# A cross-attention and routed-FFN kernel: one group of four batches for the choice of expert, the loss constant inside the loss matmuls, and a new order of the work

**Trace summary.** How to read it: one execution, slowest core, us unless ns; L and a number is a source line. 1 busy time by engine, 2 the same in 40 slices (tenths; PEclk the granted TensorE clock), 3 DMA queues, 4 the chain that set the end, 5 groups by cost and what they waited for, 6 DMA issues and landing times.

```text
span 89.3 us, 2176 instructions
## 1 busy us (share of the span) xinstructions
PE 83.3 (93%) x637; PEld 75.0 (84%) x637; DVE 68.2 (76%) x226; ACT 61.4 (69%) x184; POOL 46.2 (52%) x79
## 2 busy tenths in 40 slices
PE   5888898999999999999999999999999899999960
PEld 1166895899799979799999999999899799999950
DVE  3331468888949999989877998697997999856580
ACT  2313477667496799769889999949889169896520
POOL 5004492189789968989898658928002603000000
PEclk9999999999999999999999999999999999999999
DMA  1999999999999950000000000280003030330436
GB/s 17 336 303 313 381 354 348 361 362 368 352 347 350 347 186 18 0 0 4 0 0 4 4 7 0 62 176 4 11 0 117 0 117 0 117 117 7 138 121 212
DMA packets 12874, 13.30 MB, mean 149 GB/s; under 512 B 1104, under 2 KB 12416, under 8 KB 12800
## 3 DMA queue, kind: packets, MB, share of 16 engines
q1 hardware_dynamic: 12576, 12.92, 45.9%
q10 hardware_dynamic: 288, 0.26, 0.8%
HBM read 10.53 MB, written 2.10 MB: 141 GB/s over the span
## 4 chain that ended last, share of the span: by engine, by line
PE 58%; ACT 12%; DMA 9%; DVE 7%; SPq 6%; issue 4%; ACTq 2%; DVEq 0%
PE ps_y L937 19%; PE ps_v L937 9%; DMA cw_sb<-in_conv_wT 9%; PE ps_t L937 7%; PE ps_o L937 6%; PE ps_s L937 5%; PE ps_h L937 5%; ACT sq L485 3%; PE ps_z L1046 2%; SPq L188 2%; PE ps_s L1019 2%; DVE stats L641 2%; DVE zs L637 2%; PE ps_z L937 2%; ACTq L421 1%
## 5 line engine op out<-in xcount | busy, mean ns | idle before, releaser
L641 DVE BATCH_NORM_STATS2 stats<-x_sb 128x6 f32<-128x256 f32 x30 | 11.1, 409 | 2.7 <-DMA x_sb<-in_x 2.7
L937 PE MATMUL ps_t<-xs,mc 128*128 128x256 f32 x84 | 11.3, 284 | 0.0
L937 PEld LDWEIGHTS ps_t<-xs,mc 128*128 128x128 f32 x84 | 10.5, 188 | 0.1
L251 POOL TENSOR_TENSOR xs<-xT_sb,xs 128x512 fp32r<-128x512 f32 x6 | 7.8, 1294 | 4.6 <-ACT xs L377 4.6
L937 PE MATMUL ps_v<-wvs,cs 128*128 128x256 f32 x72 | 9.9, 287 | 0.0
L937 PE MATMUL ps_y<-wbs,zs 128*128 128x256 f32 x72 | 9.7, 285 | 0.0
L937 PE MATMUL ps_o<-vs,pts 128*128 128x256 f32 x66 | 9.3, 284 | 0.4 <-issue 0.4
L937 PEld LDWEIGHTS ps_v<-wvs,cs 128*128 128x128 f32 x72 | 9.1, 189 | 0.1
L937 PEld LDWEIGHTS ps_o<-vs,pts 128*128 128x128 f32 x66 | 8.4, 191 | 0.6 <-issue 0.6
L937 PEld LDWEIGHTS ps_y<-wbs,zs 128*128 128x128 f32 x72 | 8.7, 188 | 0.1
L251 POOL TENSOR_TENSOR cs<-cT_sb,cs 128x512 fp32r<-128x512 f32 x6 | 7.8, 1298 | 0.9 <-ACT cs L377 0.9
(11 more groups left out here) (154 smaller groups left out, 219.6 us busy)
## 6 DMA issues: line engine op xcount, KB each, us to landing
xT_sb<-in_xT SPq DMA_DIRECT2D x8, 256.0 KB, 6.9
cT_sb<-in_ctxT SPq DMA_DIRECT2D x8, 256.0 KB, 7.0
x_sb<-in_x SPq DMA_DIRECT2D x8, 256.0 KB, 7.0
cw_sb<-in_conv_wT SPq DMA_DIRECT2D x4, 512.0 KB, 8.1
out<-x_sb SPq DMA_DIRECT2D x7, 256.0 KB, 2.1
up_sb<-in_up_aug SPq DMA_DIRECT2D x2, 260.0 KB, 6.9
dw_sb<-in_down_w SPq DMA_DIRECT2D x1, 512.0 KB, 8.5
ua<-ua SPq DMA_DIRECT2D x1, 512.0 KB, 4.4
```

The costliest lines, as they stand in the source:

```text
L251: g.tensor_tensor(lo, src, raw(hi), ALU.subtract).then_inc(done, 1)
L641: v.bn_stats(stats[:, b % 2, t, :], src[:, b, t, :]).then_inc(st_ok, 1)
L937: return t.matmul(dst, lhsT, rhs, start=start, stop=stop, skip_group_check=True)
```

**Old kernel.**

| | before |
|---|---|
| median of 3 runs | 90.55 us |
| profiled execution: time, span | 91.06 us, 89.3 us |
| TensorE busy | 83.3 us, 93% |
| VectorE busy | 68.2 us, 76% |
| ScalarE busy | 61.4 us, 69% |
| GpSimd busy | 46.2 us, 52% |
| DMA | 13.30 MB, most of it in the first third of the span |

**Reference program.**

```python
# 8 batches of x and ctx, each 256 x 256; E = 8 experts, R = 64
q = layernorm(x) @ w_q; k = ctx @ w_k; v = ctx @ w_v
x = x + softmax(causal(q @ k.T / 16)) @ v
z = layernorm(x)
base = z @ base_W.T + base_b
m1, m2 = z.mean(axis=1), (z * z).mean(axis=1)          # one pair of rows per batch
inv_var = 1 / sigma**2
losses = (m2 @ inv_var.T - 2 * m1 @ (mu * inv_var).T + sum(mu * mu * inv_var)) / D
e = argmin(losses)                                      # one expert per batch
y = (relu(z @ down_W[e] + down_b[e]) @ up_W[e] + up_b[e]) @ conv_W[e].T + conv_b[e]
out = x + base + y
```

**Modification.** The groups become (0, 1, 2, 3), (4, 5), (6,) and (7,). The constant term of the losses was computed once by two matmuls, copied to SBUF and added on VectorE in every `argmin`; now each `losses(g)` accumulates it in PSUM with two matmuls of its own, and `argmin` reads PSUM. `losses` and `down` therefore wait for `pick_ok` in place of `nloss_ok`. The lists of TensorE, ScalarE, VectorE and GpSimd are put in another order; the list of DMA issues is unchanged. The lists are cut here to their early parts.

```diff
-    groups = [(b, b + 1) for b in range(0, B - 2, 2)] + [(B - 2,), (B - 1,)]
+    groups = [(0, 1, 2, 3), (4, 5), (6,), (7,)]
...
 def argmin(g):
                 dve.wait_ge(q["l_ready"], g + 1)
-                if g == 0:
-                    dve.wait_ge(q["lossc_ok"], 1)
                 n = len(groups[g])
-                v.tensor_tensor(nloss[0:n, g, :], l_ps[g], loss_c[0:n, :], ALU.add).then_inc(q["nloss_ok"], 1)
-                dve.wait_ge(q["nloss_ok"], g + 1)
-                v.max(best[0:n, g, :], nloss[0:n, g, :]).then_inc(q["best_ok"], 1)
+                v.max(best[0:n, g, :], l_ps[g]).then_inc(q["best_ok"], 1)
                 dve.wait_ge(q["best_ok"], g + 1)
-                v.max_index(pick[0:n, g, :], best[0:n, g, :], nloss[0:n, g, :]).then_inc(q["pick_ok"], 1)
+                v.max_index(pick[0:n, g, :], best[0:n, g, :], l_ps[g]).then_inc(q["pick_ok"], 1)
...
 def losses(g):
                 if g == 0:
                     pe.wait_ge(q["u_lo"], 1)
+                    pe.wait_ge(q["tab_ok"], 3)
+                    pe.wait_ge(q["ones_ok"], 1)
                 elif b1 < B - 1:
-                    pe.wait_ge(q["nloss_ok"], g)
+                    pe.wait_ge(q["pick_ok"], g)
                     pe.wait_ge(q["h_sum"], b0)
+                for j in range(KD):
+                    mm(l_ps[g], ones_col[:, 0:len(groups[g])], tab_c[:, j, :], j == 0, False)
                 tabs = [tab_m1, tab_m2]
                 for j in range(2 * KD):
-                    last = mm(l_ps[g], pooled[:, b0:b1 + 1, j], tabs[j // KD][:, j % KD, :], j == 0, j == 2 * KD - 1)
+                    last = mm(l_ps[g], pooled[:, b0:b1 + 1, j], tabs[j // KD][:, j % KD, :], False, j == 2 * KD - 1)
...
 TensorE's list, start
             first_t()
+            scores(0)
             first_v(0)
             first_v(1)
-            scores(0)
-            project_t(1)
             fold(0)
             transpose_p(0)
+            project_t(1)
             project_v(1)
-            loss_constant()
             scores(1)
             attend(0)
             project_t(2)
             transpose_p(1)
-            fold(1)
             project_v(2)
             scores(2)
             attend(1)
             project_t(3)
+            fold(1)
+            transpose_p(2)
+            transpose_z(0)
             project_v(3)
-            transpose_z(0)
-            transpose_p(2)
+            scores(3)
+            project_t(4)
+            attend(2)
             fold(2)
-            scores(3)
-            attend(2)
-            project_t(4)
-            fold(3)
             transpose_p(3)
             transpose_z(1)
             project_v(4)
             scores(4)
             attend(3)
-            losses(0)
+            fold(3)
...
 ScalarE's list, start
             mc_first()
+            t_first()
+            wv_high()
             mc_high()
-            t_first()
             x_hi(1)
             c_hi(1)
-            wv_high()
+            exps(0)
             v_hi(0)
-            exps(0)
+            pt_hi(0)
             t_hi(1)
-            pt_hi(0)
...
 VectorE's list, start
             mc_second()
             moments1(0)
+            moments1(1)
+            row_max(0)
             x1_low()
-            row_max(0)
-            moments1(1)
             c_lo(1)
-            discriminator()
+            v_lo(0)
+            pt_lo(0)
             t_lo(1)
-            pt_lo(0)
-            v_lo(0)
...
 GpSimd's list, start
-            mc_low()
-            bias_sum()
             rstd1(0)
             wv_low()
+            mc_low()
+            rstd1(1)
             x_lo(2)
-            rstd1(1)
+            c_lo(2)
+            bias_sum()
             rstd1(2)
-            c_lo(2)
             rstd2(0)
```

More of the change, by code:

```diff
@@ L81, in xattn_ffn_program @@
         half_neg = sb("half_neg", [P, QT])
-        ones_col = sb("ones_col", [P, 2])
+        ones_col = sb("ones_col", [P, 4])
         warm = sb("warm", [P, P], bf16)
@@ L100, in xattn_ffn_program @@
         tab_c = sb("tab_c", [P, KD, E])
-        loss_c = sb("loss_c", [2, E])
         xs = sb("xs", [P, 2, 2, KD, S], f32r)
@@ L128, in xattn_ffn_program @@
         pooled = sb("pooled", [P, B, 2 * KD])
-        nloss = sb("nloss", [2, len(groups), E])
-        best = sb("best", [2, len(groups), 8])
-        pick = sb("pick", [2, len(groups), 8], u32)
+        best = sb("best", [4, len(groups), 8])
+        pick = sb("pick", [4, len(groups), 8], u32)
         dsel = sb("dsel", [P, 2, KD, 2, R], f32r)
@@ L148, in xattn_ffn_program @@
         h_ps = [ps_h[:, 0:S]] * (B - 1) + [ps_z[:, 0:S]]
-        l_ps = [ps_h[0:len(g), S:S + E] for g in groups[:-1]] + [ps_z[0:1, S:S + E]]
+        l_ps = [ps_h[0:len(g), S:S + E] for g in groups[:-1]] + [ps_z[0:len(groups[-1]), S:S + E]]
         y_ps = [[ps_y[b % 2][:, t * D:(t + 1) * D] for t in range(QT)] for b in range(B)]
@@ L168, in xattn_ffn_program @@
                  "wq_summed wqc_ok mc_ready mc_f0 mc_f1 mc_hi mc_lo wv_hi wv_lo wb_hi wb_lo dw_hi dw_lo "
-                 "sg2_ok iv_ok muiv_ok tab_ok lossc_ready lossc_ok u_ready u_hi u_lo u_row u_twice "
+                 "sg2_ok iv_ok muiv_ok tab_ok u_ready u_hi u_lo u_row u_twice "
                  "x_hi x1_lo x_lo c_hi c1_lo c_lo t_ready t_f_ok t_hi t_lo v_ready v_hi v_lo st1_ok mom1_ok var1_ok rs1_ok "
                  "s_ready max_ok nmax_ok exp_ok pt_ready pt_hi pt_lo o_ready rinv_ok x2_ok st2_ok mom2_ok "
-                 "var2_ok negm_ok rs2_ok z_ok z_ready z_hi z_sq z_lo l_ready nloss_ok best_ok pick_ok dsel_ok base_ok "
+                 "var2_ok negm_ok rs2_ok z_ok z_ready z_hi z_sq z_lo l_ready best_ok pick_ok dsel_ok base_ok "
                  "h_ready h_bias h_sum h_hi relu_ok hb_ok h_lo y_ready fin_ok").split()
@@ L329, in _ @@
                 pool.wait_ge(q[done], 1)
-            mc_low()
-            bias_sum()
             rstd1(0)
             wv_low()
+            mc_low()
+            rstd1(1)
             x_lo(2)
-            rstd1(1)
+            c_lo(2)
+            bias_sum()
             rstd1(2)
-            c_lo(2)
             rstd2(0)
+            x_lo(3)
             normalize(0)
-            x_lo(3)
             c_lo(3)
-            wb_lo()
             x_lo(4)
             rstd1(3)
+            rstd2(1)
+            c_lo(4)
+            wb_lo()
             rstd1(4)
-            c_lo(4)
-            rstd2(1)
             normalize(1)
             rstd1(5)
+            c_lo(5)
+            rstd1(6)
             rstd2(2)
@@ L353, in _ @@
             normalize(2)
-            c_lo(5)
             x_lo(6)
-            c_lo(6)
-            bias_low()
-            rstd1(6)
             rstd2(3)
             normalize(3)
+            bias_low()
+            c_lo(6)
+            c_lo(7)
+            rstd1(7)
             x_lo(7)
@@ L363, in _ @@
             normalize(4)
-            c_lo(7)
-            rstd1(7)
             rstd2(5)
@@ L527, in _ @@
             mc_first()
+            t_first()
+            wv_high()
             mc_high()
-            t_first()
             x_hi(1)
             c_hi(1)
-            wv_high()
+            exps(0)
             v_hi(0)
-            exps(0)
+            pt_hi(0)
             t_hi(1)
-            pt_hi(0)
             x_hi(2)
+            v_hi(1)
             c_hi(2)
-            v_hi(1)
-            split_base_weights()
             exps(1)
-            u_hi(0)
+            t_hi(2)
             pt_hi(1)
-            t_hi(2)
@@ L545, in _ @@
             x_hi(3)
-            u_hi(1)
+            v_hi(2)
             c_hi(3)
-            v_hi(2)
-            split_down_weights()
             x_hi(4)
             exps(2)
+            split_base_weights()
             t_hi(3)
             pt_hi(2)
+            u_hi(0)
+            c_hi(4)
             z_hi(0)
-            c_hi(4)
-            x_hi(5)
+            u_hi(1)
             v_hi(3)
             z_squares(0)
-            bias_high()
-            exps(3)
-            u_hi(2)
-            t_hi(4)
@@ L563, in _ @@
[L563 to L571, removed]
+            exps(3)
+            t_hi(4)
+            x_hi(5)
+            c_hi(5)
+            pt_hi(3)
+            x_hi(6)
+            z_hi(1)
+            u_hi(2)
+            z_squares(1)
+            v_hi(4)
+            exps(4)
+            split_down_weights()
+            z_hi(2)
+            pt_hi(4)
@@ L572, in _ @@
+            t_hi(5)
+            c_hi(6)
+            z_squares(2)
+            bias_high()
+            z_hi(3)
+            v_hi(5)
+            u_hi(3)
+            exps(5)
+            c_hi(7)
+            z_squares(3)
+            pt_hi(5)
+            t_hi(6)
+            x_hi(7)
             e0 = chosen(0)
-            pt_hi(4)
             select_down(0, e0)
-            z_hi(2)
+            v_hi(6)
+            exps(6)
             e1 = chosen(1)
-            u_hi(3)
             h_low(0, e0)
-            v_hi(5)
@@ L580, in _ @@
-            z_squares(2)
-            exps(5)
-            x_hi(7)
```

(149 more changed lines are left out.)

**Estimate beforehand.** The prediction took TensorE to bound the kernel. 1.4 us for the late projection plus 0.1 for the loss matmuls, less some 0.2 of later gaps, made 1.3 us on 90.55: 91.9 us, between 90.8 and 93.1.

**Outcome.** Run time went up by 2.2%.

The changed kernel takes 92.12 us in the median of 5 runs (91.93 to 93.12), the kernel before 90.54 us (89.94 to 90.6): 1.0224 times the time, 95% interval 1.0186 to 1.0262. The ratio is worked out over all the runs, two of which took 92.77 and 93.12 us after the change; the medians alone lie 1.58 us or 1.7% apart. The profiled execution of after took 91.97 us with a span of 90.2 us. It is one of the quick ones of after, and the profile of before (91.06 us) is slower than any of its five runs here, so the two spans lie only 0.9 us apart.

A forecast was written before the change was run, and what follows sets the result against it.

The forecast's parts named there:

- The start, sized at 1.4 us: Before the first fold: TensorE waits about 2 us for the conv_wT slice, then projects batch 1 late, costing 1.4 us.
- First scores and first_v merely change places: TensorE's start: swapping these two calls was taken as neutral, with TensorE running dry near 12.1 us.
- Less some 0.2 us of the two later gaps: TensorE's later waits of 0.4 and 0.2 us: some 0.2 us of them was to be won back.
- new gaps in the middle: Middle of the kernel, ScalarE and VectorE nearly full: new gaps may come and stretch the upper side; no size given.
- The step on the loss constant: Losses on TensorE: 24 tiny matmuls in place of 22, the two more costing about 0.1 us.

**Why the prediction was right in its time and wrong in where it lay.**

The prediction said 91.9 us (90.8 to 93.1), slower; it measured 92.12 us against 90.54, with a ratio of 1.0224. The direction held: no kernel here was quicker than before beyond its interval, and what the new order adds to the idle time and the work of TensorE comes out as time. The main cause is that the new order makes TensorE idle in two places: the start up to the scores of batch 1 became 0.87 us longer (mean of two profiles with the old start against three with the new one; with the profile of before as a third it would be 0.67), and from there on its idle time rose from 0.60 to 1.21 us. The matmuls of the losses took the rest: 0.29 us more work behind the scores of batch 1, less the 0.18 us that the loss constant had taken ahead of them. Together these are 1.59 us, and the medians lie 1.58 us apart. By the ratio of all runs the loss is 2.0 us; the profiled execution of the changed kernel took 91.97 us, and what the runs of 92.77 and 93.12 us lose besides isn't seen.

The start, sized at 1.4 us. The step was: the slice of conv_wT lands near 14.1 us, TensorE runs dry for 2 us ahead of the first fold, and the projection of batch 1 comes behind it. The mechanism is there, the size was off. The slice landed at 14.13 us only in the one profile the prediction had, 7.74 us after its issue. With the fold moved ahead of the projection alone it landed at 12.41 us and the fold waited 0.34 us; with the whole new start on the old kernel it landed at 12.94 us and the fold waited 0.60 us. The first of these kernels took 1.0111 times the time of before (1.0031 to 1.0190), the second 1.0089 (1.0049 to 1.0128). The forecast 1.4 us would be 1.015: the first interval still holds it, the second, which is 0.8 us for the whole new start, doesn't. The list of DMA issues was the same in all of them. In the profile of the changed kernel itself the slice cost nothing, as TensorE came to the fold only at 13.15 us.

"First scores and first_v merely change places". This step failed. With the first scores right behind the first projection, TensorE waits 0.69 us for ScalarE's copy of t out of PSUM, in every one of the four profiles with that order; first_v had covered it. Moved alone in the kernel before, this costs 0.39% (interval 0.06% to 0.73%). With first_v put back ahead of the scores in the changed kernel, it took 91.92 us in place of 92.12, a difference within the intervals, and TensorE waited 0.74 us for the slice instead. The first wait takes time out of the second: the fold starts when both TensorE has come to it and the slice has landed, so neither move counts in full beside the other. The prediction overrated one and left the other out.

"Less some 0.2 us of the two later gaps". This step failed too. In place of gaps of 0.4 and 0.2 us the new order has 0.80 us ahead of the second losses, 0.25 us ahead of the scores of batch 7 and 0.16 us ahead of a transpose: idle 1.21 us against 0.60 in the same stretch. The prediction did name new gaps in the middle, but as a risk and not as a term. With the new start on the old kernel 0.9% remains of the loss; with the start put back as it was in the changed kernel, 2.0% (92.40 us).

Why the later part is slower is shown only in part. TensorE waits ahead of the second losses for the squares of batch 5. In the kernel before, ScalarE begins them at 67.55 us, ahead of its copies of the last batch's transposed probabilities and of v; in the changed one at 69.44 us, behind them. Cutting these squares from 256 to 8 columns shrank the wait to 0.38 us and gave nothing back (92.26 us): TensorE was 0.24 us ahead at the next transposes and lost it again later. Which other operations bind there isn't shown. The squares put back ahead of the two copies, and the four-batch group and the order of the middle taken one without the other, weren't tried. The Trainium skill, "Perfetto Trace Analysis", section "Optimization Strategy", advises to look for the gaps of the limiting engine and to make what releases them start sooner or finish faster. In this case the gap was made shorter and the time stayed, so a gap's releaser need not be what binds behind it.

The step on the loss constant held. Its row of four records at 0.24 us is two matmuls and not four, as each of them is recorded twice, but its 0.1 us for two more matmuls fits the 0.29 less 0.18 us above. With the constant alone moved, five groups kept, the kernel took 1.0021 times the time of before (0.9976 to 1.0065).

That the sum came out was partly luck: it had too much by half a microsecond in the start (1.4 for 0.87), and too little by eight tenths in the later gaps (0.2 less where it was 0.61 more).

The parts don't add. The old start in the changed kernel should have won 0.87 us and won nothing. With it two low parts come 0.35 us late from GpSimd. The first stands behind 2 us of other work in GpSimd's old list, and a fold of 1.73 us no longer stands ahead of the projection that needs it; for the second GpSimd itself waited 1.77 us for ScalarE's copy. A later transpose also waits 0.43 us for ScalarE's exponentials, where the changed kernel has one such wait of 0.16 us at another place. GpSimd takes 1.30 us for this subtraction of 128x512 where VectorE took 0.68 us for the like one. The Trainium skill, "GPSIMD Engine Reference", section "Engine selection", has GpSimd about two times slower for operations with two inputs, and the trace agrees.

**What to carry to other kernels.**

Where one engine is busy without a break, read a new order as a list of what runs while each producer finishes: swapping two calls is not neutral if one of them needs a copy that has just begun and the other doesn't (0.69 us here). Long independent work such as a fold is filler, and each place it leaves has to be looked at for what it had covered. A wait for an early DMA should be sized with a spread from several executions, and if a measured part is put back and nothing comes back, look for the next wait that took its place before the cause is dropped.

**What the runs showed of the hardware that was not expected.**

With the same list of DMA issues, the first slice of conv_wT (512 KB) was issued at 6.38 to 6.65 us. It landed at 12.41, 12.73, 12.94 and 13.23 us in the four profiles in which the first fold, moved ahead of a projection, waits for it, 6.02 to 6.60 us after the issue, and at 14.13 us, 7.74 us after it, in the profile of before. There the issue of the first two slices also kept the queue for 2.02 us, where it took 0.98 or 0.99 us in the eight other profiles. So the landing from which the prediction was worked out was the latest of five. The times of one kernel spread as well: 17 of 19 runs of the kernel before took 89.85 to 91.17 us, the other two 91.27 and 92.11. Whether that comes from the landing isn't shown. Even the 1.3 us of the first 17 are more than the whole new start costs on the old kernel (0.9%, or 0.8 us).
